# A graph layer's edge pipeline: z3 in eight groups over two steps, the softmax's turns one step later, and the residual of even steps summed by TensorE and copied by ScalarE

### What is the reference?

```python
h = relu(layernorm(x))                          # x: 50000 x 128
h = (h @ W_node.T).reshape(N, 4, 32)            # four heads
e = (edge_attr @ W_edge.T).reshape(E, 4, 32)
att = sum(concat([h[src], h[dst], e]) * a)      # one number per edge and head
att = where(att > 0, att, 0.2 * att)
m = maximum(segment_max(att, dst), 0)
ex = exp(att - m[dst])
denom = segment_sum(ex, dst) + (E - deg) * exp(-m)
w = ex / denom[dst]
out = x + segment_sum(w * h[src], dst)
```

### What was edited?

z3's 96 matmuls are cut into eight groups of 12, four in the step g = 3 and four in g = 4, placed between the other work of TensorE. The softmax's `normalise` moves from g = 7 to g = 0 of the next block, the transposition of the weights from g = 0 to g = 1, and the other small pieces of VectorE are dealt out anew; `weigh`, `sums`, `outputs` and the store are one step later. In even steps TensorE first multiplies `xn` by the identity into `p_out` (one matmul with 512 columns), sums the four units onto it, and ScalarE copies the bank to `o` at the start of its step; in odd steps VectorE adds as before.

```diff
-    MULTIPLIED, HELD, WEIGHED, SUMMED, ADDED, STORED = 2, 3, 17, 18, 19, 20
+    MULTIPLIED, HELD, WEIGHED, SUMMED, ADDED, STORED = 2, 3, 18, 19, 20, 21
...
+        def copied(s):
+            return s % 2 == 0
+        def wait_outputs(engine, steps):
+            wait(engine, out_copied, (steps + 1) // 2)
+            wait(engine, out_added, steps // 2)
...   # VectorE, small pieces
-                    if closing and g == 7 and n < 7:
-                        normalise(c, n)
+                    if g == 0 and n < 7 and 0 <= b - 2 < ROUNDS:
+                        normalise(b - 2, n)
-                    if closing and g == 0:
-                        variances(c, n)
-                    if closing and g == 1 and n < 3:
-                        variances(c, 8 + n)
+                    if closing and g == 0 and n >= 4:
+                        variances(c, n - 4)
+                    if closing and g == 1 and n >= 1:
+                        variances(c, n + 3)
...
-                if within(t - ADDED):
+                if within(t - ADDED) and not copied(t - ADDED):
                     outputs(t - ADDED)
...   # ScalarE
             def step(t):
+                s = t - ADDED
+                if within(s) and copied(s):
+                    act.wait_ge(sums_done, s + 1)
+                    wait(act, out_stored[s % OR], 16 * (s // OR))
+                    nc.scalar.copy(o[:, s % OR, :, :], bank_of_sums(s)[:, :, :]).then_inc(out_copied, 1)
...
-                if t % GB == 6 and 0 <= t // GB - 1 < ROUNDS:
+                if t % GB == 7 and 0 <= t // GB - 1 < ROUNDS:
                     exponentials(t // GB - 1)
...   # TensorE
             def sums(s):
-                wait(pe, out_ready, bank_before(s))
+                wait_outputs(pe, bank_before(s))
...
+                if copied(s):
+                    pe.wait_ge(node_loaded[s % NL], 16 * (s // NL + 1))
+                    nc.tensor.matmul(bank_of_sums(s)[:, :, :], ident[:, :], xn[:, s % XN, :, :], start=True, stop=False)
                 pe.wait_ge(v_ready, s + 1)
                 for i in range(GU):
-                    last = nc.tensor.matmul(bank_of_sums(s)[:, i, :], mask[:, s % SH, i, :], v[:, s % SH, i, :], start=True, stop=True)
+                    last = nc.tensor.matmul(bank_of_sums(s)[:, i, :], mask[:, s % SH, i, :], v[:, s % SH, i, :],
+                                            start=not copied(s), stop=not copied(s) or i == GU - 1)
...
+                def z3_part(k):
+                    if g in (3, 4) and 0 <= c < ROUNDS:
+                        ...
+                        first_unit = (g - 3) * BU // 2 + k * GU
+                        for u in range(first_unit, first_unit + GU):
+                            for j in range(3):
+                                last = nc.tensor.matmul(p_z3[:, c % 2, u, :], maskT[:, (GB * c + u // GU) % MR, u % GU, :],
+                                                        tgt3[:, j, u, :], start=j == 0, stop=j == 2)
...
+                z3_part(0)
                 if within(t - MULTIPLIED):
                     products(t - MULTIPLIED)
+                z3_part(1)
...
                 if within(t - SUMMED):
                     sums(t - SUMMED)
+                z3_part(2)
                 bank_of_h(t)
+                z3_part(3)
```

More of the change, by code:

```diff
@@ L438, in gat_layer @@
         idx = sb("idx", [P, 3, BU], i32)
-        rel_col = sb("rel_col", [P, 4, BU])
+        rel_col = sb("rel_col", [P, 5, BU])
         short_of = sb("short_of", [C, 2])
@@ L560, in gat_layer @@
         h_done, h_sb, tgt_done, edge_done = sem("h_done"), sem("h_sb"), sem("tgt_done"), sem("edge_done")
-        v_ready, sums_done, out_ready = sem("v_ready"), sem("sums_done"), sem("out_ready")
+        v_ready, sums_done, out_added, out_copied = sem("v_ready"), sem("sums_done"), sem("out_added"), sem("out_copied")
         var_ready, guess_ready, rstd_steps = sem("var_ready"), sem("guess_ready"), sem("rstd_steps")
@@ L600, in load_nodes @@
                 r, _ = part(s)
-                wait(sp, out_ready, s - XN + 1)
+                wait_outputs(sp, s - XN + 1)
                 if r == LAST:
@@ L701, in step @@
                     if r == LAST:
-                        sp.wait_ge(out_ready, s + 1)
+                        sp.wait_ge(out_copied if copied(s) else out_added, s // 2 + 1)
                         at = group_base(s % GB) + CHAIN
@@ L802, in columns @@
                     dve.wait_ge(rel_turned, r + 1)
-                    nc.vector.tensor_copy(rel_col[:, r % 4, :], bank[:, BU:2 * BU]).then_inc(relcol_ready, 1)
+                    nc.vector.tensor_copy(rel_col[:, r % 5, :], bank[:, BU:2 * BU]).then_inc(relcol_ready, 1)
                 elif n == 2 and r < LAST:
@@ L1003, in outputs @@
                 wait(dve, out_stored[s % OR], 16 * (s // OR))
-                nc.vector.tensor_tensor(o[:, s % OR, :, :], bank_of_sums(s)[:, :, :], xn[:, s % XN, :, :], ALU.add).then_inc(out_ready, 1)
+                nc.vector.tensor_tensor(o[:, s % OR, :, :], bank_of_sums(s)[:, :, :], xn[:, s % XN, :, :], ALU.add).then_inc(out_added, 1)
             def masks(s):
@@ L1012, in masks @@
                 nc.vector.tensor_tensor(mask[:, s % SH, :, :], iota_ps.unsqueeze(1).broadcast_to([P, GU, P]),
-                                        rel_col[:, r % 4, us].unsqueeze(2).broadcast_to([P, GU, P]), ALU.is_equal)
+                                        rel_col[:, r % 5, us].unsqueeze(2).broadcast_to([P, GU, P]), ALU.is_equal)
             def weigh(s):
@@ L1149, in small @@
                 def small(n):
-                    if closing and g == 0:
-                        variances(c, n)
-                    if closing and g == 1 and n < 3:
-                        variances(c, 8 + n)
-                    if g == 1 and n == 3 and 0 <= b - 2 < ROUNDS:
-                        weight_columns(b - 2)
[L1157 to L1168, removed]
+                    if g == 0 and n < 7 and 0 <= b - 2 < ROUNDS:
+                        normalise(b - 2, n)
@@ new lines, in small @@
+                    if closing and g == 0 and n >= 4:
+                        variances(c, n - 4)
+                    if turning and g == 1 and n < 4:
+                        columns(r, n)
+                    if closing and g == 1 and n >= 1:
+                        variances(c, n + 3)
+                    if turning and g == 2 and n < 2:
+                        columns(r, n + 4)
+                    if advancing and g == 2 and n == 2:
+                        row_advance(r, 0)
+                    if g == 2 and n == 3 and 0 <= b - 2 < ROUNDS:
+                        weight_columns(b - 2)
@@ L1169, in small @@
+                    if closing and g == 2 and n >= 3:
+                        targets(c, n - 3)
+                    if advancing and g == 3 and n in (0, 1, 4, 6, 7):
+                        advance(r, (0, 1, 4, 6, 7).index(n))
+                    if closing and g == 3 and 2 <= n < 4:
+                        segments(c, n - 2)
                     if closing and g == 3 and n == 5:
                         attention(c, 0)
-                    if closing and g == 4 and n < 3:
-                        attention(c, n + 1)
@@ L1173, in small @@
-                    if advancing and g == 4 and n >= 3:
-                        advance(r, n - 3)
-                    if advancing and g == 5 and n == 0:
-                        advance(r, 5)
[L1177 to L1180, removed]
-                    if closing and g == 7 and n < 7:
-                        normalise(c, n)
+                    if advancing and g == 4 and n == 0:
+                        advance(r, 5)
@@ L1183, in small @@
+                    if advancing and g == 4 and 1 <= n < 3:
+                        row_advance(r, n)
+                    if closing and g == 5 and 3 <= n < 6:
+                        attention(c, n - 2)
+                    if closing and g == 6 and n >= 4:
+                        maxima(c, n - 4)
                     if t == 1 and n >= 4:
@@ L1281, in step @@
                     relu_nodes(t)
-            for t in range(STEPS + 2 * GB):
+            for t in range(STEPS + STORED):
                 step(t)
@@ L1375, in step @@
                 c, r = b - 1, b + 1
-                if g == 0 and 0 <= b - 2 < ROUNDS:
-                    pe.wait_ge(wrow_ready, b - 1)
-                    nc.tensor.transpose(pw_c[:, b % 2, :, :].rearrange("p u h -> p (u h)"), wrow[:, :], ident[:, :]).then_inc(w_T, 1)
                 if g == 0 and 2 <= r < ROUNDS:
@@ L1390, in step @@
                     nc.tensor.matmul(flat_out[0:1, 0:1], wrong[:, :], ones[:, 0:1], start=True, stop=True).then_inc(wrong_summed, 1)
[L1391 to L1400, removed]
+                def z3_part(k):
+                    if g in (3, 4) and 0 <= c < ROUNDS:
+                        if g == 3 and k == 0:
+                            pe.wait_ge(tgt3_ready, c + 1)
+                            pe.wait_ge(maskT_ready, GB * (c + 1))
```

(24 more changed lines are left out.)

### What does the profiler show before the change?

One profiled execution on the slowest core, in us unless ns is written; L12 is line 12 of the kernel. 1 busy time (PEld: TensorE's weight loads), 2 busy tenths in 40 slices (PEclk: granted clock), 3 DMA queues, 4 the chain that ended last, 5 costly groups with the idle time before them and its releaser, 6 DMA issues.

```text
span 705.2 us, 19953 instructions
## 1 busy us (share of the span) xinstructions
PE 601.4 (85%) x5703; PEld 582.4 (83%) x5703; DVE 541.7 (77%) x1779; ACT 475.2 (67%) x1373; POOL 458.1 (65%) x488
## 2 busy tenths in 40 slices
PE   0149599898998999999999898699998999999964
PEld 0139498797998989999899898698998989999953
DVE  2335365677978889797998979769889797897996
ACT  0049489676876787876879768567797676987400
POOL 0477777777777777777777777747777677671000
PEclk9999778799899999998989989888999888999979
DMA  1378666578788778787888877768888777785233
GB/s 45 83 168 190 140 163 134 144 186 178 189 204 172 199 173 207 203 177 189 200 179 205 170 189 199 176 171 195 188 211 181 204 208 192 198 212 162 68 98 97
DMA packets 210240, 120.70 MB, mean 171 GB/s; under 512 B 79328, under 2 KB 195716, under 8 KB 210116
## 3 DMA queue, kind: packets, MB, share of 16 engines
q1 hardware_dynamic: 193986, 89.25, 49.2%
q0 software_dynamic: 15232, 29.85, 20.7%
q10 hardware_dynamic: 914, 0.33, 0.2%
HBM read 89.61 MB, written 29.95 MB: 170 GB/s over the span
## 4 chain that ended last, share of the span: by engine, by line
PE 42%; SPq 14%; DVE 13%; issue 11%; DMA 11%; ACT 5%; POOL 3%; DVEq 0%; ACTq 0%; POOLq 0%
PE p_out L1325 9%; PE p_h L1335 9%; PE p_att L1358 7%; SPq L618 5%; PE p_node L1370 4%; DMA first_edge_scratch<-first_i 4%; PE p_src L1365 4%; PE p_att L1398 3%; PE p_att L1354 3%; DMA dst_win<-padded_dst_scratch,first_i 3%; POOL xs L757 2%; DVE o L1004 2%; ACT rs L1240 2%; PE p_h L1342 2%; DMA hs<-in_dst_dram 2%
## 5 line engine op out<-in xcount | busy, mean ns | idle before, releaser
L757 POOL DMA_INDIRECT xs<-in_x_dram,idx x448 | 432.0, 964 | 154.8 <-issue 147.1
L1240 ACT ACTIVATE rs<-xs,negmean 128x128 f32<-128x128 f32 x448 | 145.2, 414 | 74.0 <-DVE negmean L998 73.9
L1325 PE MATMUL p_out<-v,mask 128*128 128x128 f32 x824 | 134.9, 314 | 27.9 <-DVE o L1004 17.2
L1247 ACT ACTIVATE rn<-xn,negmean 128x128 f32<-128x128 f32 x448 | 143.0, 402 | 0.0
L1335 PE MATMUL p_h<-w_h,rsT 128*128 128x132 f32 x896 | 141.5, 309 | 0.0
L1325 PEld LDWEIGHTS p_out<-v,mask 128*128 128x128 f32 x824 | 115.5, 217 | 31.4 <-DVE o L1004 18.7
L1264 ACT COPY hs<-p_h 128x528 f32<-128x528 f32 x112 | 67.0, 598 | 109.0 <-PE p_h L1335 94.3
L1335 PEld LDWEIGHTS p_h<-w_h,rsT 128*128 128x128 f32 x896 | 130.4, 221 | 0.0
L1358 PE MATMUL p_att<-w_tgt,rnT 128*128 128x4 f32 x896 | 123.3, 261 | 1.3 <-issue 1.3
L1358 PEld LDWEIGHTS p_att<-w_tgt,rnT 128*128 128x128 f32 x896 | 116.8, 203 | 1.3 <-issue 1.3
L978 DVE BATCH_NORM_STATS2 moments<-xs 128x6 f32<-128x256 f32 x224 | 92.2, 417 | 22.5 <-DMA xs<-in_x_dram,idx 22.5
(11 more groups left out here) (152 smaller groups left out, 611.3 us busy)
## 6 DMA issues: line engine op xcount, KB each, us to landing
xn<-in_x_dram SPq DMA_DIRECT2D x104, 256.0 KB
out_dram<-o SPq DMA_DIRECT2D x104, 256.0 KB
ef<-in_edge_attr_dram SPq DMA_DIRECT2D x448, 32.0 KB
rel_row<-relative_node_scratch SPq DMA_DIRECT2D x56, 256.0 KB
xs<-in_x_dram,idx POOLq DMA_INDIRECT x448
xn<-in_x_dram SPq DMA_DIRECT2D x8, 176.0 KB
out_dram<-o SPq DMA_DIRECT2D x8, 176.0 KB
same_as_before_scratch<-same SPq DMA_DIRECT2D x14, 64.5 KB
```

The source lines that it names most:

```text
L757: gp.indirect_dma_start(out=xs[:, s % XS, i, :], out_offset=None, in_=x, in_offset=bass.IndirectOffsetOnAxis(ap=idx[:, r % 3, u:u + 1], ax ...
L1240: last = nc.scalar.activation(rs[:, s % SH, i, :], xs[:, s % XS, i, :], ACT.Relu, bias=negmean[:, s % SH, i // 2, 0, i % 2:i % 2 + 1])
L1247: last = nc.scalar.activation(rn[:, s % SH, i, :], xn[:, s % XN, i, :], ACT.Relu, bias=negmean[:, s % SH, i // 2, 1, i % 2:i % 2 + 1])
L1325: last = nc.tensor.matmul(bank_of_sums(s)[:, i, :], mask[:, s % SH, i, :], v[:, s % SH, i, :], start=True, stop=True)
```

### How fast was the old version?

| | before |
|---|---|
| profiled execution: own time / span | 706.91 us / 705.2 us |
| mean granted TensorE clock, share of full speed | 0.901 |
| TensorE (PE) matmul busy | 601.4 us (85%) |
| VectorE (DVE) busy | 541.7 us (77%) |
| ScalarE (ACT) busy | 475.2 us (67%) |
| GpSimd (POOL) busy | 458.1 us (65%) |
| DVE add of the residual into `o` from `p_out`, 103 times | 70.4 us, 683 ns each |
| ACT copy `hs<-p_h`, 128x528, 112 times | 67.0 us, 598 ns each |
| ACT waiting for PE, before `hs<-p_h` | 94.3 us |
| PE waiting for DVE, before `p_out` | 17.2 us in 17 waits |

### What was expected?

TensorE was taken to bound the kernel: a round of 37.0 + 3.6 + about 0.6 = 41.2 us, 1.2 less, gives 14 us over 11.6 rounds, plus about 1 us in the tail; predicted 693 us, range 676 to 711.

### What happened to the run time?

Change in run time: +1.5%.

The kernel after the change takes 722.79 us, the median of four runs (713.66 to 727.76); the kernel before, run beside it, 707.52 us (706.63 to 711.08, four runs). The ratio is 1.0149 with a 95% interval of 1.0082 to 1.0217: slower by about 1.5%. The median counts all four runs, the ratio leaves out the two that were disturbed. The profiled execution took 713.66 us, its span is 711.8 us.

A forecast was written before the change was run, and what follows sets the result against it.

The forecast's parts named there:

- TensorE bounds the kernel where the change acts: Rounds with sums: TensorE's rows stand end to end, an undisturbed step takes 4.23 us, a round about 42.4 us.
- the 5.4 us: TensorE's round: 42.4 us against 37.0 undisturbed; waits and slow clock some 4.6, rest small gaps; the change should remove most.
- the identity matmul costs 0.85 to 0.97 us: Added on TensorE in even steps: 512 columns at that cost, four a round, 3.4 to 3.9 us a round.
- the forecast 41.2: TensorE's round after the change: 37.0 + 3.6 + about 0.6 us of left-over gaps, 1.2 us less than before.
- z3 in groups leaves the clock up: z3 on TensorE: groups of 12 between wide matmuls should avoid the granted clock of 0.53 for 3.5 us.
- VectorE frees the bank in time: Block end: losing four adds of about 0.6 us a round and spreading its heaviest step ends TensorE's 1.36 us wait.
- the tail gains little, about 1 us: End of the kernel: some ten adds leaving VectorE against one more step of depth, a gain of about 1 us.
- The way to the other side that was named: Clock still falls twice a round, only the wait goes: round 43.8 us, time about 724; slower in all had 0.20.

### Why was the prediction wrong?

**That TensorE bounds the kernel where the change acts: this step failed.** It was read from matmul rows that stand end to end and from a round of "about 42.4 us", of which 5.4 us were called waits and slow clock that the change could win back. That 42.4 is the shortest of the six rounds from 156.58 to 420.27 us (333.89 to 376.34 us between two transpositions of `z_l`, of which TensorE does one a round); the six took 43.9 on average. The pace was set by the two engines that issue the transfers. GpSimd needs 1.25 us from one gather to the next, about 43 us a round, and up to round 9 it ran nearly back to back in both kernels. SyncE issues at 46.2 us a round in the kernel before and 46.1 in the changed one, with 14.2 and 11.2 us of waiting in 490; once its lead was used up, a round took 45.6 and 46.2 us. So winning back the 5.4 us on TensorE could not shorten a round whose pace others set.

The main cause of the missing gain is shown by cutting SyncE's issue alone, from four edge loads a step to one with the bytes unchanged (it fills all four units with the first one's edges). The kernel before went from 705.27 to 691.40 us (ratio 0.9863, 0.979 to 0.9936) and the changed one to 699.09, with TensorE's work as it was; a round then took 43.0 and 42.8 us, and the gathers ended at 626.9 and 625.3 us, at the same pace with the change and without.

The Trainium skill, Perfetto Trace Analysis, section "What 'DMA-bound' means", lists as one way of being bound on DMA that the sequencer of the issuing engine is solid with DMA slices, and says that such a slice is the making of descriptors and not the movement of data. The trace agrees with the second: four edge loads took 1.91 us to issue, and one load of as many rows and bytes 0.38 us, the median of 88. It differs in the first: SyncE's issues fill some 300 of the 490 us, and yet it hardly waited.

**That the identity matmul costs 0.85 to 0.97 us: right.** It took 0.94; the rate of columns named for it gives the upper end, and no row gives the lower. With it an undisturbed round of TensorE, at a granted clock of 1.00 throughout, is 289.80 - 247.83 = 41.97 us between two transpositions of `z_l`, 0.8 above the forecast 41.2, and still below GpSimd's 43. Put alone into the kernel before, 53 us of these matmuls took it from 705.27 to 716.65 us, 2.0% longer. With the whole residual part taken out of the change, the median was 718.21 us, 1.0263 of the kernel before where the change had 1.0149: nothing was given back in the median, though in its one trace the last step began its mask 6.5 us earlier than in the change.

**That z3 in groups leaves the clock up: right only in part.** From 150 to 640 us the mean granted clock rose from 0.90 to 0.96, but it was 1.00 in only three of the twelve stretches of z3's groups from 144.8 to 647.4 us, and 0.76 to 0.92 in the other nine. In four of these nine TensorE had waited for 0.84 to 2.34 us in the 5 us before; with SyncE's issue cut, where the waits on ScalarE's copy are gone, five of twelve still lay below 1.00. Under the pace of the two issuing engines the higher clock brought no time that shows.

**That VectorE frees the bank in time: right, by the adds that left it.** TensorE's waits for VectorE's add fell from 17.2 us to 1.3; with all adds back on VectorE and its pieces still spread they were 17.1. In place of them ScalarE's copy waits for late stores, 30.9 us in all, because SyncE's lead is used up: with SyncE's issue cut these waits were gone.

**That the tail gains little, about 1 us: this term was mis-sized, with the wrong sign.** This is the main part of the loss that the traces show. From the last step's mask to the end the kernel took 56.0 us in place of 51.0, and 56.7 in place of 50.9 with SyncE's work cut. One step of depth, put alone into the kernel before, made the drain 1.8 us longer. The larger part is read from the trace as the softmax taken a step later: `normalise` of the round before the last, which ended 2.8 us behind the last mask, now ends 8.5 us behind it, 2.72 of them a wait for the exponentials. Depth alone left that at 2.8, and without the residual part it was 7.5, so neither of these two makes it; with only the last round's softmax on its old places the drain was still 55.2 us, and the round before it was not put back in any run. The residual part gave some back, since the drain without it is 58.8 us.

**The way to the other side that was named (the clock falls all the same, 724 us) came near the measured 722.79 by luck:** the clock rose on average, though it did not stay up, and the time was lost elsewhere. In the profiled pair, 5.0 of the 6.6 us are the drain, the other 1.6 lie before it.

What stays open: the profiled execution of the change was its fastest, and the others, up to 727.76 us, have no trace; where they lost the further time was not seen. Of the 6.0 us that one more step of depth alone cost (710.76 against 704.75), the drain explains 1.8; in the traces the rest lies before it, where the gathers end at 643.6 us in place of 638.7. It is of the size by which single runs of the kernel before differ (700.66 to 710.63) and wasn't traced to a cause. Nor was a kernel tried in which GpSimd also has less to do, which would show whether the change gains where TensorE sets the pace.

### What carries over to other kernels?

Before pricing work on the busiest compute engine, lay one round of each issuing engine end to end, with the gaps that the page leaves out of busy time, and compare it with the round that is measured; an engine at 65% can be full. When engines stand within a few us a round of one another (here TensorE 42, GpSimd 43, SyncE 46), relief of any but the slowest gains little, while added work on another soon shows (here 53 us on TensorE cost 2.0%). A stage put one step later is paid in the drain, where its waits lie open (here 5.0 to 5.8 us in all): count the drain separately.

### What did the runs show of the hardware?

One f32 matmul of the program with 512 columns (two instructions and two weight loads in the trace) took 0.94 us, hardly less than four of 128 columns with eight of each (0.97 us): here the columns were paid, not the number of matmuls. One SyncE load that fills four tiles took 0.38 us to issue, four loads with the same rows and bytes 1.91 us: here the issue was paid by the instruction. With about as many bytes in total (89.25 and 89.23 MB on that queue) the kernel then took 691.40 us in place of 705.27.
